# GpSimd's label rows wait for VectorE's cross tile of the same chunk

## The edit

Before its rows of a chunk that has a place among the cross tiles (0 to 49), GpSimd now also waits until VectorE has finished the cross tile behind which VectorE's own rows of that chunk stand. Chunks 50 to 79 have no such wait.

```diff
                 n, turn = label_slot(c)
                 pool.wait_ge(s_lab[n], 16 * turn)
+                if c in LABEL_X:
+
+                    pool.wait_ge(s_cr, LABEL_X[c] + 1)
                 for k in range(LK - pool_rows(c), LK):
                     sl = labels(c)[:, k * E:(k + 1) * E]
                     ins = pool.tensor_tensor(sl, sl, o8[:, t % 2, :], ALU.mult)
```

## What the kernel has to compute

```python
# x: 512 x 50 x 300 embeddings; label_embedding: 512 x 200 x 300; all float32
q1 = attn_pool(x, mask, w1, b1, w2)
q2 = attn_pool(x, mask, w3, b3, w4)
h = concat([q1, q2], axis=1) @ w5 + b5                 # 512 x 300
f6 = h @ w6 + b6
iu, ju = triu_indices(300, k=1)                        # 44850 pairs
cross = h[:, iu] * h[:, ju] * (v @ v.T)[iu, ju]
f7 = cross @ w7 + b7                                   # 512 x 300
out8 = concat([f6, f7], axis=1) @ w8 + b8              # 512 x 300
z = einsum('bu,bku->bk', out8, label_embedding)        # 512 x 200
y = relu(relu(concat([z, dense_ctx]) @ W_top1 + b_top1) @ W_top2 + b_top2) @ W_top3
```

## The kernel as it stood

| | us |
|---|---|
| time, median of 3 runs | 1115.49 (1115.4 to 1116.85) |
| the profiled execution, its own time | 1113.87 |
| its span in the profile | 1112.1 |
| TensorE matmul busy | 944.6 (85%) |
| VectorE busy | 824.7 (74%) |
| ScalarE busy | 257.8 (23%) |
| GpSimd busy | 414.7 (37%) |

### Profiler output for the unedited kernel

One profiled execution on the slowest core, in us unless ns is written; L12 is line 12 of the kernel. 1 busy time (PEld: TensorE's weight loads), 2 busy tenths in 40 slices (PEclk: granted clock), 3 DMA queues, 4 the chain that ended last, 5 costly groups with the idle time before them and its releaser, 6 DMA issues. The chain is left out here.

```text
span 1112.1 us, 12967 instructions
## 1 busy us (share of the span) xinstructions
PE 944.6 (85%) x3730; PEld 681.6 (61%) x3730; DVE 824.7 (74%) x2964; ACT 257.8 (23%) x1013; POOL 414.7 (37%) x459
## 2 busy tenths in 40 slices
PE   0584889999999999998999999989999998895212
PEld 0253447677677777776777777667777566664212
DVE  4860898987987444449999744698888787779974
ACT  2533150423514000004221000202230031005453
POOL 7777717556520000017432000443320531113774
PEclk9788899999999999999999999999999999998555
DMA  8645988899856346997999984889899989998993
GB/s 247 227 115 161 303 296 274 304 316 320 293 173 183 128 131 230 415 394 272 412 407 414 412 336 173 266 303 392 354 384 411 374 303 406 404 406 362 427 427 151
DMA packets 102758, 342.07 MB, mean 308 GB/s; under 512 B 10787, under 2 KB 65325, under 8 KB 92446
## 3 DMA queue, kind: packets, MB, share of 16 engines
q1 hardware_dynamic: 88974, 308.45, 72.8%
q0 software_dynamic: 9600, 30.73, 9.0%
q10 hardware_dynamic: 4112, 2.06, 0.7%
HBM read 338.22 MB, written 2.98 MB: 307 GB/s over the span
## 5 line engine op out<-in xcount | busy, mean ns | idle before, releaser
L963 PE MATMUL acc<-raw,cross 125*128 125x300 f32 x2872 | 762.4, 421 | 44.9 <-DVE cross L639 33.9
L963 PEld LDWEIGHTS acc<-raw,cross 125*128 125x128 f32 x2872 | 537.6, 191 | 255.9 <-DVE cross L639 51.5
L639 DVE SCALAR_TENSOR_TENSOR cross<-first,g,second 125x128 f32<-125x128 f32 (+1 forms) x946 | 421.3, 482 | 170.2 <-PE acc L963 126.6
L548 POOL TENSOR_TENSOR stream<-stream,o 128x300 f32<-128x300 f32 x175 | 148.9, 881 | 518.5 <-DVE o L671 349.8
L536 POOL DMA_INDIRECT stream<-in_pair,idx x200 | 201.9, 1010 | 111.2 <-issue 58.2
L582 DVE SCALAR_TENSOR_TENSOR junk<-stream,wsc 128x300 f32<-128x300 f32 x400 | 168.9, 464 | 15.3 <-DMA stream<-in_pair,idx 15.3
L688 DVE CUSTOM_DVE_ANT_0 stream<-stream,xp 128x300 f32<-128x300 f32 x385 | 152.7, 459 | 8.2 <-DMA stream<-in_lab 7.9
L922 PE MATMUL xp<-stream,early 128*128 128x301 f32 x400 | 111.8, 430 | 9.4 <-DVE early L614 9.4
L824 ACT ACTIVATE stream<-stream 128x300 f32<-128x300 f32 x175 | 76.8, 441 | 112.5 <-POOL stream L548 112.5
L922 PEld LDWEIGHTS xp<-stream,early 128*128 128x128 f32 x400 | 77.8, 195 | 38.6 <-DVE early L614 11.9
L720 ACT ACTIVATE xp<-stream 128x300 f32<-128x300 f32 x200 | 84.7, 424 | 53.0 <-DMA stream<-in_pair,idx 37.9
(11 more groups left out here) (81 smaller groups left out, 333.7 us busy)
## 6 DMA issues: line engine op xcount, KB each, us to landing
raw<-in_w SPq DMA_DIRECT2D x158, 900.0 KB, 7.0
stream<-in_lab SPq DMA_DIRECT2D x56, 1500.0 KB, 10.6
second<-h_rows SPq DMA_DIRECT2D x82, 256.0 KB, 9.2
early<-in_lab SPq DMA_DIRECT2D x9, 1500.0 KB, 11.5
spare<-in_lab SPq DMA_DIRECT2D x9, 1500.0 KB, 11.2
second<-h_rows SPq DMA_DIRECT2D x76, 128.0 KB, 5.8
raw<-in_lab SPq DMA_DIRECT2D x4, 1500.0 KB, 24.6
stream<-in_pair,idx POOLq DMA_INDIRECT x200, 4.9
```

Source lines behind the costliest of these rows:

```text
L548: ins = pool.tensor_tensor(sl, sl, o8[:, t % 2, :], ALU.mult)
L639: dve.scalar_tensor_tensor(chunks(cross[0:TP, x % CR, 0:(hi - lo) * P]), first[0:TP, lo:hi, k, :], g[0:TP, TR * r + k:TR * r + k + 1], chu ...
L963: ins = pe.matmul(acc[:, t, 0:E], cross[0:TP, x % CR, (t - lo) * P:(t - lo + 1) * P], raw[0:TP, v % RAWS, n * E:(n + 1) * E], start=False, ...
```

## On the chip

The edit saved 1.4% of the run time.

The kernel takes 1099.51 us (median of 4 runs, 1096.69 to 1100.27) against 1115.45 us before on the same chip: ratio 0.9864, 95% interval 0.9838 to 0.9889, so 1.4% or about 16 us less. The profiled execution took 1099.3 us, with a span of 1097.5 us, 14.6 us less than the span before.

A forecast was written before the change was run, and what follows sets the result against it. The prediction took TensorE to bound the kernel from 480 to about 900 us, falling behind only in GpSimd's bursts. Gains of about 6 and 1 us, less 0.5 us backlog, made 6.5 us: 1115.5 - 6.5 = 1109.0 us, range 1103 to 1114.5 us.

The forecast's parts named there:

- GpSimd's burst slows the cross tiles: When an out8 row becomes ready, GpSimd's burst makes VectorE's seven cross tiles take 6.25 us, against 2.85 us where GpSimd is quiet.
- VectorE's label rows do not suffer: Inside the burst, VectorE's label rows, with one operand in PSUM, keep about 0.39 us each.
- a chunk costs VectorE 5.6 us: Seven-tile chunk with products beside label rows: about 2.85 + 2.7 = 5.6 us, against 9 us in the burst, about 7 on TensorE.
- The stall of the first two bursts: TensorE's stall of 3.6 + 4.9 us at the first two bursts, less some 2.5 us: about 6 us gained.
- the out8 wait: Some 2.5 us in which VectorE waits for the out8 row itself, taken off the first two bursts' gain.
- The third burst: Stall of 2.0 us where transfers fill up (DMA at 1.03 from 920 to 1000 us); 1 us of it counted as gain.
- The backlog beside the last cross tiles: Chunks 50 to 57, now multiplied after tile 932 beside the last cross tiles, cost about 0.5 us.
- Label buffers that come free later: Strongest way to slower: buffers free some 4 us after the tile, saturated tail begins later, 1119 us; chance of slower 0.07.

## Afterwards

### Why the prediction was wrong in size, and its main mechanism right

The main cause, shown by leaving its traffic out: in the kernel before, GpSimd multiplied the eight loaded chunks in one burst whenever a block's out8, the other factor of its label rows, was ready, and each product slowed the cross tile (the operand that TensorE waits for) that VectorE was making from 0.47 to 1.03 us (the duration of one two blocks wide). TensorE ran out of cross tiles three times. With the order of before, but the products cut from 300 to 8 columns, TensorE was ahead of the kernel before by 4.2, 11.2 and 20.0 us after the three bursts, the same as with the change, and the kernel took 1097.5 us against 1115.9 us. The Trainium skill, "SBUF — State Buffer", section "Who interferes with whom", says that a VectorE instruction with two SBUF inputs contends with a GpSimd instruction that reads SBUF, and that one with at most one SBUF input, outside the 2-port perf modes, does not. The trace agrees: 1.03 against 0.47 us for cross tiles, and label rows with one operand in PSUM start 0.39 us apart with and without a product beside them.

- *GpSimd's burst slows the cross tiles, VectorE's label rows do not suffer.* Right. With the label rows' second operand moved to SBUF and nothing else, three of seven rows took 1.0 us instead of 0.39 us, and the one run took 1156.1 us, beside 1118.6 us of the kernel before.
- *The change puts the products beside the label rows, so a chunk costs VectorE 5.6 us, less than TensorE's 7.* Right: 2.85 us for seven tiles, and 99 matmuls in the first 25 us. But the place is the smaller part. With the products spread in the same way but beside the cross tiles, a chunk took VectorE 7.17 us against 7.07 us on TensorE, so the loss of a burst shrank to about 0.1 us a chunk, and the time was 1101.5 us. Spreading gives most of the gain.
- *The stall of the first two bursts is 3.6 + 4.9 us, less 2.5 us for the out8 wait, so 6 us.* This step failed. The two gave 4.2 + 7.0 = 11.2 us. It had two errors. TensorE's busy time was read as its work: in the second burst it was busy 21.09 of 26 us, which is 81%, but began 75 matmuls where 104 fit (100 in 25 us undisturbed), 72%; the 29 missing ones are 7.2 us at 4 per us. The Trainium skill, "Trainium Kernel Development and Optimization", section "Performance Expectations", calls matmul busy time a bad metric of how close a kernel is to roofline; here it hid a third of the stall. And the 2.5 us taken off were not there. In the first burst VectorE waits 6.2 us for the out8 row with the change too (the first line below, from the waits of its copy `o`), and TensorE does not wait for a cross tile there. In the second, VectorE's wait of 4.1 us is one for a buffer of the ring, which stands full while TensorE makes the out8 row; TensorE waits 0.3 us (the other two lines, 703 to 718 us):

```profile
PE acc L988: 6.2, 1
...
DVE cross L642 <- PE acc L966: 4.1, 1, 4.1
...
PE acc L966 <- DVE cross L642: 0.3, 1, 0.3
```

- *The third burst is 2.0 us, of which 1 us counts because transfers are full.* Failed in size. It was 8.8 us. The window that was read, 870 to 895 us, showed 2.0 us of idle time, but up to the cross tile that began at 894.2 us TensorE lost 5.7 us against the kernel with the change: busy time was again read as work. The other 3 us were lost by 898.7 us, behind the window. That part is lost again was right: with the waits on the first two blocks alone the last tile came 9.9 us early instead of 13.8, so the third block's waits brought 3.9 us. Between cross tiles 780 and 930 of 946 about 3 us go: TensorE's waits for w7 from 900 to 1000 us rise from 8.4 to 11.5 us, a wait of 1.8 us for a cross tile goes, and the lower granted clock costs some 1.7 us more, an estimate from windows with 0.83, 0.95 and 0.88 against a single one with 0.83 before. That the transfers take the time back fits these numbers, but no run isolated it, and with the short products only 1.4 us went from tile 780 to the last one.
- *The backlog beside the last cross tiles costs 0.5 us.* Too small: with it put behind the last tile, TensorE came to its last tile 2.8 us earlier and the kernel took 1096.4 us.
- *Label buffers that come free later make it slower, 1119 us.* Not seen. DMA does pause at 990 to 1000 us with the change (share 0.18), and the kernel before had a pause of its own at 1010 to 1020 us (share 0.65); but from the last block's sum to the end it is 102.0 us with the change and 101.7 us before, so the tail as a whole was only 0.3 us longer.

In TensorE's time the account is 4.2 + 7.0 + 8.8 - 3.4 - 2.8 = 13.8 us, where 3.4 us is what is lost after tile 780 with the backlog put behind the last tile, against 6.5 us forecast; the profiled pair also differs by 1.2 us from the start of the program. The range, 1103 us at the lowest, was built on the too small stalls.

### What to carry to other kernels

Where a side engine may run ahead, it empties its whole buffer at once the moment its last operand is ready; tie each portion to the consumer's pace, and look for the place where the leftovers then land. To price a starved stretch of TensorE, compare its count of matmuls with that of an undisturbed stretch, and follow the lead tile by tile. When VectorE and GpSimd must run together, let one of VectorE's operands lie in PSUM or put the products beside such instructions.

### What the runs showed of the hardware

Two instructions that collide do not simply queue up. Inside the first burst of the kernel before, six cross tiles and six products run side by side (timeline, 498.9 to 504.4 us for VectorE and 499.5 to 505.1 us for GpSimd):

```profile
498.72 5.85 DVE L639 SCALAR_TENSOR_TENSOR cross<-first,g,second 125x256 f32<-125x256 f32 x6
```

```profile
499.45 5.81 POOL L548 TENSOR_TENSOR stream<-stream,o 128x300 f32<-128x300 f32 x6
```

One of each goes by every 0.96 us, from start to start ((5.85 - 1.04) / 5 us, where 1.04 us is the duration of the last), both slowed; alone a cross tile takes 0.40 us ((2.85 - 0.48) / 6) and a product 0.78 us ((2.38 - 0.82) / 2), 1.18 us together. Label rows with both operands in SBUF and products went by every 1.01 us, where 0.39 + 0.78 would be 1.17. The Trainium skill, "SBUF — State Buffer", section "SBUF: two separate sides", has the one that starts first keep the shared port pair for its whole instruction, and the other fully blocked; by that, as an estimate from the times alone, the pairs would take 1.18 and 1.17 us, and the measured 0.96 and 1.01 us decide: part of the two overlaps.
